# A second conditioning weight loaded and multiplied in two halves, and the first one issued first

**Trace summary.** How to read it: one execution, slowest core, us unless ns; L and a number is a source line. 1 busy time by engine, 2 the same in 40 slices (tenths; PEclk the granted TensorE clock), 3 DMA queues, 4 the chain that set the end, 5 groups by cost and what they waited for, 6 DMA issues and landing times.

```text
span 212.2 us, 3614 instructions; the slowest of 8 cores (209.2 to 212.2 us)
## 1 busy us (share of the span) xinstructions
PE 186.3 (88%) x1373; PEld 116.2 (55%) x1373; DVE 135.6 (64%) x341; ACT 112.7 (53%) x225; POOL 37.1 (18%) x40
## 2 busy tenths in 40 slices
PE   1578788979979999998998999989887999898984
PEld 0233443324556676674565777644553457587873
DVE  7143659784669999625368997633499814783464
ACT  2112492698256477724375561566836688701760
POOL 7412244032972000012030000210003000030000
PEclk9999999699999999999999999999999699999999
DMA  4999992000097300000000000000000000000002
GB/s 36 322 280 324 330 321 88 0 3 2 0 297 234 117 3 0 3 2 0 0 0 3 0 3 0 0 5 0 2 0 3 0 3 0 0 0 0 3 0 99
DMA packets 7314, 13.15 MB, mean 62 GB/s; under 512 B 1272, under 2 KB 4860, under 8 KB 7298
## 3 DMA queue, kind: packets, MB, share of 16 engines
q1 hardware_dynamic: 7298, 12.93, 19.5%
HBM read 12.40 MB, written 0.53 MB: 61 GB/s over the span
## 4 chain that ended last, share of the span: by engine, by line
PE 64%; DVE 11%; ACT 11%; issue 5%; POOL 5%; DMA 3%; SPq 0%; ACTq 0%; DVEq 0%; POOLq 0%
PE pF L1079 10%; PE pF L942 10%; PE pS L922 8%; PE pV L1021 7%; PE pX L1009 5%; ACT probs L539 4%; PE pF L922 4%; DVE neg_max L803 3%; DMA probs<-in_t 3%; PE pS L994 3%; PE pT L922 2%; PE pS L981 2%; POOL w_fc_lo L431 2%; POOL rope_s L458 2%; PE pX L1087 2%
## 5 line engine op out<-in xcount | busy, mean ns | idle before, releaser
L539 ACT ACTIVATE probs<-pX 128x512 f32<-128x512 f32 x64 | 35.6, 601 | 15.5 <-PE pX L1009 15.2
L803 DVE TENSOR_REDUCE neg_max<-pS 128x2 f32<-128x512 f32 x44 | 29.4, 684 | 5.8 <-PE pS L994 5.1
L1079 PE MATMUL pF<-w_fo,hidden 128*128 128x256 f32 x96 | 22.2, 384 | 0.0
L1009 PE MATMUL pX<-qT,kT 64*128 64x256 f16 x128 | 19.5, 283 | 2.8 <-ACT probs L539 1.1
L1021 PE MATMUL pV<-probs,v_ones 128*32 128x256 f32 x256 | 18.5, 410 | 1.1 <-ACT probs L539 0.9
L1079 PEld LDWEIGHTS pF<-w_fo,hidden 128*128 128x128 f32 x96 | 17.8, 190 | 3.1 <-issue 0.8
L994 PE MATMUL pS<-kT,qT 64*128 64x256 f16 x88 | 16.0, 285 | 1.6 <-DVE neg_max L803 0.9
L922 PE MATMUL pS<-w_qkv,h_a 128*128 128x512 f32 x32 | 15.9, 618 | 0.0
L450 POOL TENSOR_TENSOR xb<-x,gate 128x512 f32<-128x512 f32 x4 | 5.1, 1268 | 56.7 <-DVE x L714 56.7
L1009 PEld LDWEIGHTS pX<-qT,kT 64*128 64x128 f16 x128 | 6.5, 95 | 13.6 <-ACT probs L539 6.9
L552 ACT ACTIVATE hidden<-pF,half_gate_b 128x256 f32<-128x256 f32 x16 | 7.6, 474 | 11.8 <-PE pF L942 11.6
(11 more groups left out here) (174 smaller groups left out, 364.0 us busy)
## 6 DMA issues: line engine op xcount, KB each, us to landing
w_fc<-in_fc SPq DMA_DIRECT2D x4, 512.0 KB, 10.5
w_fo<-in_fo SPq DMA_DIRECT2D x2, 1024.0 KB, 13.2
w_qkv<-in_qkv SPq DMA_DIRECT2D x4, 384.0 KB, 10.4
hidden<-in_ada SPq DMA_DIRECT2D x1, 1536.0 KB, 14.5
probs<-in_fc SPq DMA_DIRECT2D x2, 512.0 KB, 14.2
gate<-gates_dram SPq DMA_DIRECT2D x2, 512.0 KB, 4.7
probs<-in_t SPq DMA_DIRECT2D x1, 512.0 KB, 5.8
x<-in_x SPq DMA_DIRECT2D x2, 256.0 KB, 9.9
```

Source lines behind the costliest of these rows:

```text
L539: act.activation(probs[:, n % PRING].rearrange("p k t -> p (k t)"), pX[n % 2][:, :], ACT.Exp, scale=SCALE).then_inc(sem("b_exp"), 1)
L803: dve.tensor_reduce(neg_max[:, t, 2 * p + e:2 * p + e + 3:2], tiles(use_bank(("score", n))[:, :]), AX.X, ALU.max, negate=True).then_inc(se ...
L1009: ins = pe.matmul(pX[n % 2][:, k * TOK:(k + 1) * TOK], kT[s][rows, n // 2, k * P:(k + 1) * P], qT[s][rows, n // 2], start=True, stop=True)
L1079: ins = pe.matmul(pF[t][:, 0:D], hid["f"][:, k, t * P:(t + 1) * P], weights["fo", layer][:, k], start=(k == 0), stop=(k == HT - 1))
```

**Starting point.**

- median of 3 runs: 213.97 us (213.3 to 214.01)
- the profiled execution: 213.93 us, span 212.2 us on its slowest core (core 2)
- spans of the 8 cores: 209.2 to 212.2 us
- mean granted TensorE clock: 0.984 on core 2, 0.990 to 1.000 on the others
- busy share of the span: TensorE 88%, VectorE 64%, ScalarE 53%, GpSimd 18%
- chain that ended last: TensorE 64%, VectorE 11%, ScalarE 11%, DMA 3%

**Task.**

```python
n_head = 16
tp = _swiglu(time_emb @ w_t1 + b_t1) @ w_t2 + b_t2
shift1, scale1, shift2, scale2 = jnp.split(tp, 4, axis=-1)
h = _rmsnorm(x, g1) * (1.0 + scale1[:, None, :]) + shift1[:, None, :]
x = x + _mha(h, w_qkv, b_qkv, w_ao, b_ao, n_head)
h = _rmsnorm(x, g2) * (1.0 + scale2[:, None, :]) + shift2[:, None, :]
x = x + _ffn(h, w_fc, b_fc, w_fo, b_fo)
...
mod = jax.nn.silu(c) @ ada_w.T + ada_b          # second layer: six vectors from one product
```

**Change tried.**

`w_t2` is loaded and multiplied in two halves of its columns. The half for the attention (`t2.0`) is loaded ahead of the QKV weight, the other one (`t2.1`) behind it; each has its own copy out and transposition. `w_t1` is issued ahead of the conditioning input and the bias columns. The tables of all four engines are new: around the first QKV the steps move as shown, further on neighbours change places.

```diff
     "PE": """
-        c00.warm.0 c00.t1.0 c00.warm.0 c00.t1t.0 c00.warm.0 c00.warm.0 c00.warm.0 c00.warm.0 c00.warm.0
-        c00.warm.0 c00.warm.0 c00.t2.0 c00.warm.0 c00.warm.0 c00.warm.0 c00.t2t.0 a00.turn_x.0 a00.qkv.0
-        a00.qkv.1 a00.qkv.2 a00.qkv.3 c00.ada.0 a00.turn.0 c00.warm.0 c00.warm.0 c00.warm.0 c00.warm.0
-        c00.warm.0 c00.warm.0 c00.warm.0 a00.turn.1 a00.turn.2 a00.turn.3 a00.score.0 a00.score.1 c00.adat.0
...
+        c00.warm.0 c00.t1.0 c00.warm.0 c00.warm.0 c00.warm.0 c00.t1t.0 c00.warm.0 c00.warm.0 c00.warm.0
+        c00.warm.0 c00.t2.0 c00.t2t.0 a00.turn_x.0 c00.warm.0 c00.t2.1 a00.qkv.0 a00.qkv.1 a00.qkv.2
+        a00.qkv.3 c00.warm.0 c00.t2t.1 c00.warm.0 c00.warm.0 c00.warm.0 c00.warm.0 c00.ada.0 a00.turn.0
+        c00.warm.0 c00.warm.0 a00.turn.1 a00.turn.2 a00.turn.3 a00.score.0 a00.score.1 a00.score.2
...
     "DVE": """
-        c00.silu.0 c00.wide.0 c00.t1e.0 c00.t1b.0 c00.t1act.0 a00.stats.0 a00.rstd.0 a00.norm.0 c00.t2e.0
-        a00.norm.1 c00.mods0.0 a00.h.1 a00.cos.0 c00.mods0.1 a00.sin.0 a00.cos.1 a00.sin.1 a00.qkr.0
-        a00.rows.0 a00.qkr.1 a00.rows.1 a00.keep.1 c00.adae.0 a00.keep.3 a00.smax.0 a00.smax.1 a00.smax.2
...
+        c00.wide.0 c00.t1e.0 a00.stats.0 c00.silu.0 c00.t1b.0 c00.t1act.0 a00.rstd.0 a00.norm.0 c00.t2e.0
+        a00.norm.1 c00.mods0.0 a00.h.1 c00.t2e.1 a00.cos.0 a00.sin.0 a00.cos.1 a00.sin.1 a00.qkr.0
+        a00.rows.0 a00.qkr.1 c00.adae.0 a00.rows.1 c00.mods0.1 a00.keep.1 a00.keep.3 a00.smax.0 a00.smax.1
...
     "ACT": """
-        c00.tanh.0 c00.t1tanh.0 a00.squares.0 a00.squares.1 a00.h.0 a00.qk.0 a00.qk.1 a00.v.0 a00.hi.0
+        a00.squares.0 a00.squares.1 c00.tanh.0 c00.t1tanh.0 a00.h.0 a00.qk.0 a00.qk.1 a00.v.0 a00.hi.0
...
+            load(w_t1, a["t1"].rearrange("(k p) n -> p k n", p=P), "t1_in")
             load(cond[:], a["cond"].rearrange("(k p) s -> p k s", p=P), "cond_in")
             load(b_col[:], a["b_col"], "cols_in")
-            load(w_t1, a["t1"].rearrange("(k p) n -> p k n", p=P), "t1_in")
...
             for k in range(KT):
-                load(w_t2[k], a["t2"][k * P:(k + 1) * P, :], f"t2_{k}_in")
+                load(w_t2[k][:, 0:2 * D], a["t2"][k * P:(k + 1) * P, 0:2 * D], "t2_0_in")
             for k in range(KT):
                 load_rows("qkv", 0, k, 0, 3 * D)
+            for k in range(KT):
+                load(w_t2[k][:, 2 * D:4 * D], a["t2"][k * P:(k + 1) * P, 2 * D:4 * D], "t2_1_in")
             load(rope[:], a["rope"].rearrange("(t p) c -> p t c", p=P), "rope_in")
...
                 elif kind == "t2":
-                    for k in range(KT):
-                        pe.wait_ge(sem(f"t2_{k}_in"), 16)
+                    pe.wait_ge(sem(f"t2_{n}_in"), 16 * KT)
                     pe.wait_ge(sem("t1_act"), 1)
-                    spread(pX[0], w_t2, act_wide, 2 * P, "t2_mm")
+                    after(pe, "t2_rows", n)
+                    spread(pX[0], [w[:, 2 * D * n:2 * D * (n + 1)] for w in w_t2], act_wide, P, "t2_mm")
                 elif kind == "t2t":
-                    turn_rows(pX[1], 2, "t2_rows", "t2_turned")
+                    after(pe, "tp_made", n)
+                    turn_rows(pX[1], 1, "t2_rows", "t2_turned", n)
```

**Outcome.** Change in run time: +2.0%.

The changed kernel takes 217.76 us (median; 215.76 to 218.75) against 213.63 us for the kernel before, measured beside it: 1.0197 times as long, with a 95% interval of 1.0157 to 1.0237. It is 4.1 us slower. Its profiled execution took 217.6 us, and the spans of its cores go from 212.2 to 215.5 us.

What follows compares the result with a forecast made beforehand. Transfers ahead of QKV set the pace: bytes in near 15 us, less 0 to 1 us, plus about 0.6 us, so QKV starts at about 15.5 us, 1.1 us sooner; other tables 0. Forecast 212.8 us, range 211.2 to 214.8.

Steps and rivals of the forecast that it cites:

- faster as the likeliest case: Whole kernel: faster was given 0.47, same 0.30, slower 0.23, at a predicted 212.8 us.
- The modulated x comes earlier: First attention's modulation: needs half the second conditioning weight's columns, so its matmuls stop waiting for all; no limit on QKV.
- QKV starts 1.1 us sooner, near 15.5 us: TensorE's first QKV product, at 16.61 us before: starts at about 15.5 us, 1.1 us sooner, once all bytes are in.
- all bytes in near 15 us: Transfers ahead of QKV: issued from 4.30 to 5.74 us, 9.3 us in the median, so in near 15 us before.
- the first weight's earlier issue: Start of the kernel: first conditioning weight issued two places earlier than at 1.73 us, worth up to 1 us.
- 0.6 us on the second half's matmuls: TensorE just ahead of QKV: half of the 1.07 us of matmuls adds about 0.6 us to QKV's start.
- Nothing in the sum for QKV's pace: QKV product of 7 us: growth of 2 to 3 us at the slow rate was named only as a risk.
- the strongest way to a slower kernel: TensorE idles longer ahead of QKV and runs it slowly: 2 to 3 us more, 215.5 us; slower had 0.23.
- The rest of the new tables is worth 0, give or take 1 us: Engine tables beyond first QKV: only swap neighbours and move second layer's conditioning work; 0 with 1 us either way.

**Why the prediction was wrong.**

The main cause of the loss is TensorE's clock: in the changed kernel TensorE waits idle twice ahead of the first QKV product, and that product then runs at the lower of its two levels, 1.2 of 2.4 GHz. On six cores the granted clock had fallen by then; on the other two no fall is recorded, but equal matmuls were slow there from the start. On the slowest core four QKV matmuls took 3.78 instead of 1.98 us, and the stage from the first QKV matmul to the copy of V took 9.0 instead of 7.1 us in the median core. With twelve more matmuls on zeros in the two gaps, and nothing else changed, the stage took 7.1 us on all eight cores, and the loss shrank from 1.97% (1.57 to 2.37) to 0.56% (0.18 to 0.94): 3.0 of the 4.1 us.

What made the gaps is only in part shown. The first product moved ahead by 1.8 us in the median core, but the first half's, which waits for its transfer, by only 1.2, and the second half's transfer then held QKV back; and the new table also has only nine matmuls on zeros ahead of QKV, where the kernel before had twelve. No run has the halves with the old table, so the shares of the two stay open.

The prediction was 212.8 us with a range of 211.2 to 214.8, faster as the likeliest case; 217.76 was measured. Step by step:

- **The modulated x comes earlier: right.** It was complete at 14.0 instead of 15.4 us in the median core. That only half of the second conditioning weight is needed for it was worth 1.4 us there.
- **QKV starts 1.1 us sooner, near 15.5 us: wrong.** It started at 16.5 us in the median core, 0.8 later than the 15.7 before (the prediction read 16.6 on the slowest core). The prediction saw that the second half's product stands ahead of QKV, but two terms of its sum were off. It put all bytes in near 15 us less up to 1 us for the first weight's earlier issue; the second half's product started at 15.5 us. The first weight did land some 2 us sooner, but by 15 us the core had moved 3.09 MB either way: the rate fell to 84 GB/s while the small loads, now behind that weight, were in flight. And it put 0.6 us on the second half's matmuls; at the lower clock they took 1.08. By the prediction's own terms the sum is 14.6 to 15.6 us, of which 15.5 is the late end.
- **Nothing in the sum for QKV's pace: wrong, and this was the step that decided.** The prediction named the lower clock as the strongest way to a slower kernel, with 2 to 3 us and 215.5 us, but left it out of the sum and gave "slower" 0.23. The mechanism was right and its size was close (1.9 us in the median core, 2.6 on the slowest); the 215.5 us were short as the late start of QKV and GpSimd's step came on top. The rows at hand could have put it into the sum: in the kernel before, 16 matmuls of 128 columns had taken as long as 16 of 256, so TensorE was known to start slow, and the change pulled the first product forward by 1.6 us (7.05 to 5.45 us on core 0) without pulling the next ones as far. The matmuls on zeros in front of the second product then ended 2.3 us ahead of it.
- **The rest of the new tables is worth 0, give or take 1 us: wrong at the edge.** The new tables do more than exchange neighbours. GpSimd's sum of x and the output bias now stands behind the rope products of the second sequence, and the first residual waits for it. With that one step put back, the stretch that ends in the residual took 6.1 us again instead of 7.1, and from the copy of V to the first power of the feed-forward norm 37.7 us instead of 38.5, so 0.8 us of the delay was gone. The time alone (1.61% over, 0.85 to 2.38) is too uncertain to show it. Another 0.3 us lies behind the first power of the feed-forward norm (149.2 instead of 148.9 us to the end), with a cause that stays open.

Two things were not in the prediction at all. First, even where QKV does not wait for the second half, the halves gain little. With the second half moved behind two QKV products, QKV started 1.9 us sooner, but on six of the eight cores it still ran at the lower clock and the kernel stayed 1.86% (1.07 to 2.65) over. With seven more matmuls on zeros and GpSimd's step back as well, V was copied 1.2 us sooner than before the change, and yet the time was that of the kernel before (0.9996, 0.9953 to 1.0039). The second half's weight lies in the tiles that rope writes, so rope cannot begin until it is multiplied: rope began 5.4 us after QKV instead of 3.0, and the copy of V and the first reciprocal lay 30.3 us apart instead of 29.4. Splitting a transfer moved the wait from one consumer to the next.

Second, some cores show a later fall of the clock, between 33 and 50 us: four before the change and four after it, in the profiled executions. It costs such a core about 1.2 us between the copy of V and the first reciprocal (30.6 against 29.5 us), and 3.1 us on one core after the change. With the gaps filled no core showed it, so a part of the 3.0 us may be this later fall. The cores without it bound its share: four of the changed kernel have spans of 212.2 to 213.4 us, and with the gaps filled the seven whose clock never fell have 210.0 to 210.9, on average 2.3 us less. By these two profiled executions most of the 3.0 us is not the later fall.

How the granted clock came to fall is read from core 0 of the changed kernel (windows: stretch, its length, busy times of TensorE, its weight loads, VectorE, ScalarE and GpSimd, then the clock, the DMA share and GB/s):

```profile
9.00:11.00 2.00, 0.46 (x2) 0.00 (x0) 0.65 (x6) 1.21 (x6) 0.56 (x1) 1.00 1.00 344
11.00:13.00 2.00, 0.83 (x17) 0.59 (x18) 1.83 (x9) 0.00 (x0) 0.22 (x1) 0.84 0.98 332
13.00:15.00 2.00, 1.57 (x6) 0.87 (x5) 0.98 (x5) 0.56 (x1) 0.00 (x0) 0.50 0.86 249
...
21.00:24.00 3.00, 3.00 (x6) 0.98 (x5) 1.57 (x2) 0.60 (x1) 1.21 (x1) 0.73 1.04 336
24.00:27.00 3.00, 3.00 (x14) 1.98 (x14) 2.17 (x3) 0.86 (x2) 1.24 (x1) 1.00 0.91 285
```

TensorE is busy 0.46 of 2 us from 9 us on; the clock then falls to 0.50, that is 1.2 of 2.4 GHz, stays there through the first QKV products and comes back between 21 and 24 us, while TensorE is busy all the time. The Trainium skill, page "TensorE: Matmul & The Clock Gate", section "HAM oscillation — how this bites in real kernels", describes the same pattern: waits for transfers between short stretches of matmuls let the clock fall, so that the next stretch starts slow. This trace agrees, with 3.78 us for matmuls that take 1.98 at full clock; the clock fell behind the gap of 2.3 us, which ended with a step of VectorE 0.2 us after the transfer had landed, and the gap of 1.4 us that ended with a transfer came while it was low.

**What to carry to other kernels.**

When a change lets one engine finish early and then wait, ask what the wait does to the engine itself: here TensorE ran the next stage at its lower clock behind idle gaps of 2.3 and 1.4 us (on the slowest core), and matmuls on zeros in the gaps gave back 3.0 us. Before splitting a transfer, follow the part that now comes last to all who wait for it, the tiles it lies in included. In a regenerated table of steps, look for what each moved step releases: one step of 1.3 us on GpSimd, an engine that is busy for 17% of the span, cost 0.8 us.

**What the hardware showed that I had not expected.**

The granted clock does not tell all of a core's start. On core 1 of the changed kernel it reads 1.00 (the third figure from the right) for 17 to 20 us:

```profile
17.00:20.00 3.00, 3.00 (x5) 1.17 (x4) 0.00 (x0) 0.00 (x0) 0.00 (x0) 1.00 0.89 267
```

Yet the four QKV matmuls that run there took as long as on core 0, where it reads 0.50 (timeline of core 1):

```profile
17.06 3.78 PE L927 MATMUL pS<-w_qkv,h_a 128*128 128x512 f32 x4
```

On core 1 the first half's matmuls had taken 1.08 us as well, where core 0's took 0.64, and the next four QKV matmuls, from 21.14 us on, took 1.98. So this core seems to have been at the lower level from the start until then, and its record shows neither that nor the rise. The durations of equal matmuls have to be compared.
